# A graph network on one core: stores and copies on one queue, stages and halves in another order, and GpSimd's gathers ahead of its scatters

### Which function is being tuned?

```python
h = jnp.maximum(_layernorm(x, axis=-1), 0.0)
x = x + _L0_gnn_ref(h, ...)        # per edge: products of h[src] with edge_attr, four 64x64 weights,
                                   # a small net on the edge's length, then segment_sum over dst
h = jnp.maximum(_layernorm(x, axis=-1), 0.0)
Wh = jnp.einsum('nf,hfd->hnd', h, W)             # 8 heads of 32
e = leaky_relu(s1[:, src] + s2[:, dst], 0.2)     # s1, s2: Wh times a
ex = jnp.exp(e - segment_max(e, dst)[:, dst])
attn = ex / segment_sum(ex, dst)[:, dst]
x = x + segment_sum(attn[:, :, None] * Wh[:, src], dst)
```

### What was edited?

In the first loop the three stores move from ScalarE's queue to SyncE's, where each group has its stores and two of the 100 copies; VectorE takes the statistics of the sources ahead of the targets. In the second loop VectorE's order becomes logits, maxima, weights, quotients, found rows, rescaling, marked steps; weights and quotients are made in two halves, each with its own signal; TensorE's order changes, with the look-up cut in two and the last projections, the placed scores and the turned maxima behind the sums; the maxima are turned by six transposes of 40 partitions instead of six matmuls of 128; ScalarE's order follows; masks are loaded one group earlier; and GpSimd sends four gathers and then four scatters, where it sent them in turns.

```diff
 SyncE
-            for k in range(COPIES):
-                copy(k)
-            sp.wait_ge(factor_out, CHUNKS)
-            for j in range(3):
-                load_src(j)
+            for g in range(NG + 5):
+                if there(g):
+                    keep_rows(g)
+                for k in (2 * g, 2 * g + 1):
+                    if k < COPIES:
+                        copy(k)
+                if there(g - 2):
+                    keep_target(g - 2)
+                if there(g - 5):
+                    keep_normed(g - 5)
+                if g == CHUNKS:
+                    sp.wait_ge(factor_out, CHUNKS)
+                    for j in range(3):
+                        load_src(j)
...
-                if j >= 2 and there(j + 1):
-                    load_masks(j + 1)
...
+                if j >= 1 and there(j + 2):
+                    load_masks(j + 2)
 GpSimd
                 if there(j + 4):
                     wait_past(pool, turn_done, j * G)
                     pool.wait_ge(from_ready, j + 5)
+                    for u in range(G):
+                        gather(by_slot, io.h_rows, from_rows, j + 4, u, rows_in)
                 if there(j - 4):
-                    pool.wait_ge(result_ready, j - 3)
-                for u in range(G):
-                    if there(j + 4):
-                        gather(by_slot, io.h_rows, from_rows, j + 4, u, rows_in)
-                    if there(j - 4):
+                    for u in range(G):
+                        if u % 2 == 0:
+                            pool.wait_ge(result_ready, 2 * (j - 4) + u // 2 + 1)
                         scatter(j - 4, u)
 VectorE, first loop
+                if there(g + 2):
+                    source_stats(g + 2)
                 if there(g - 2):
                     targets(g - 2)
-                if there(g + 2):
-                    source_stats(g + 2)
 VectorE, second loop (weigh and quotients also in two halves of two tiles)
             for j in range(NG + 3):
+                if there(j - 1):
+                    logits(j - 1)
                 if there(j):
                     maxima(j)
+                if there(j - 1):
+                    weigh(j - 1)
+                if there(j - 3):
+                    quotients(j - 3)
                 if there(j + AHEAD):
                     find_rows(j + AHEAD, 7)
-                if there(j - 1):
-                    logits(j - 1)
-                    weigh(j - 1)
+                if there(j - 1) and j > 1:
+                    rescale(j - 1)
                 if there(j + AHEAD + 1):
                     mark_steps(nth_lookup(j + AHEAD + 1), GE)
-                if there(j - 3):
-                    quotients(j - 3)
-                if there(j - 1) and j > 1:
-                    rescale(j - 1)
 TensorE
-                pe.matmul(ps[:, 7, 0:SK], run_max[:, (j - 1) % R3, tile_cols(G - 1)], sh.ident[:, 0:SK], start=True, stop=True)
-                for u in range(G):
-                    pe.matmul(ps[:, 7, (1 + u) * SK:(2 + u) * SK], run_max[:, j % R3, tile_cols(u)], sh.ident[:, 0:SK], start=True, stop=True)
-                pe.matmul(ps[:, 7, (G + 1) * SK:(G + 2) * SK], run_max[:, j % R3, 0:1].broadcast_to([P, P]),
-                          sh.ident[:, 0:SK], start=True, stop=True).then_inc(tops_turned, 1)
+                before = run_max[0:SK, (j - 1) % R3, tile_cols(G - 1)]
+                first = run_max[0:SK, j % R3, 0:1].broadcast_to([SK, P])
+                blocks = [before] + [run_max[0:SK, j % R3, tile_cols(u)] for u in range(G)] + [first]
+                for k, block in enumerate(blocks):
+                    last = pe.transpose(ps[:, 7, k * SK:(k + 1) * SK], block, sh.ident[0:SK, 0:SK])
+                last.then_inc(tops_turned, 1)
...
                 for u in range(G):
                     if sums:
                         sum_weighted(j - 2, u)
-                    if turns and u < G - 1:
+                    if turns and u < 2:
                         turn(j + 1, u + 1)
+                        project(j + 1, u)
+                    if u == 2 and looks:
+                        wait_past(pe, tops_out, j)
+                        pe.wait_ge(next_ready, 1)
+                        look_up(nth_lookup(j + AHEAD), GE, 7, range(0, 2))
+                    if u == 3 and looks:
+                        look_up(nth_lookup(j + AHEAD), GE, 7, range(2, G))
                     if sums:
                         add_carried(j - 2, u)
-                    if turns:
-                        project(j + 1, u)
-                    if u == 1 and there(j + AHEAD):
-                        wait_past(pe, tops_out, j)
-                        pe.wait_ge(next_ready, 1)
-                        look_up(nth_lookup(j + AHEAD), GE, 7)
-                    if u == 2 and turns:
-                        place_scores(j + 1)
-                        turn_score(j + 1, 0)
-                        turn_score(j + 1, 1)
-                    if u == 3 and there(j):
-                        turn_maxima(j)
+                if turns:
+                    turn(j + 1, 3)
+                    project(j + 1, 2)
+                    project(j + 1, 3)
+                    place_scores(j + 1)
+                    turn_score(j + 1, 0)
+                    turn_score(j + 1, 1)
+                if there(j):
+                    turn_maxima(j)
 ScalarE, second loop
             def group(j):
                 sums, turns = there(j - 2), there(j + 1)
+                if there(j - 1):
+                    maxima_out(j - 1)
+                if turns:
+                    rows_out(j + 1, 0)
                 for u in range(G):
-                    if turns:
-                        if u == 0:
-                            rows_out(j + 1, 0)
-                        if u < G - 1:
-                            rows_out(j + 1, u + 1)
+                    if turns and u < 2:
+                        rows_out(j + 1, u + 1)
+                        projected(j + 1, u)
+                    if u == 0 and there(j - 1):
+                        exponentials(j - 1)
                     if sums:
                         totals_out(j - 2, u)
-                    if turns:
-                        projected(j + 1, u)
-                    if u == 0 and there(j - 1):
-                        maxima_out(j - 1)
-                    if u == 2 and there(j - 1):
-                        exponentials(j - 1)
+                if turns:
+                    rows_out(j + 1, 3)
+                    projected(j + 1, 2)
+                    projected(j + 1, 3)
```

More of the change, by code:

```diff
@@ L597, in load_kept, with keep_rows, keep_target, keep_normed @@
                 sp.dma_start(keep[:, slot], io.keep[j]).then_inc(kept_in[slot], 16)
+            def keep_rows(g):
+                sp.wait_ge(norm0.relu_done, (g + 1) * G)
+                sp.dma_start(by_edge(io.h_rows, g), rows[:, g % D]).then_inc(rows_kept[g % D], 16)
+            def keep_target(g):
+                sp.wait_ge(z_done, g + 1)
+                sp.wait_ge(prod_ready, g + 1)
+                sp.dma_start(io.keep[g], keep[:, g % D]).then_inc(stored[g % D], 16)
+            def keep_normed(g):
+                sp.wait_ge(normz.relu_done, (g + 1) * G)
+                sp.dma_start(by_edge(io.h_rows, NG + g), zh[:, g % 2]).then_inc(zh_kept[g % 2], 16)
             def load_src_row(n, of):
@@ L904, in weigh @@
                 out = weighted[:, j % 2]
-                dve.tensor_tensor(out[:, 0:G, :, 0:HID], wh[:, j % R3, :, :, 0:HID],
-                                  out[:, 0:G, :, HID:HW].broadcast_to([P, G, HEADS, HID]), ALU.mult).then_inc(weighted_ready, 1)
+                for h in range(2):
+                    two = slice(2 * h, 2 * h + 2)
+                    dve.tensor_tensor(out[:, two, :, 0:HID], wh[:, j % R3, two, :, 0:HID],
+                                      out[:, two, :, HID:HW].broadcast_to([P, 2, HEADS, HID]), ALU.mult).then_inc(weighted_ready, 1)
             def rescale(j):
@@ L915, in quotients @@
                 dve.wait_ge(total_out, (j + 1) * G)
-                wait_past(dve, result_ready, j)
+                wait_past(dve, result_ready, 2 * j)
                 dve.reciprocal(inv[:], total[:, j % R3, :, :, HID]).then_inc(result_step, 1)
[L918 to L921, removed]
+                dve.wait_ge(result_step, j * 3 + 1)
+                for h in range(2):
+                    two = slice(2 * h, 2 * h + 2)
+                    dve.tensor_tensor(shared_out[:, two].rearrange("p g (h d) -> p g h d", h=HEADS), total[:, j % R3, two, :, 0:HID],
+                                      inv[:, two].unsqueeze(3).broadcast_to([P, 2, HEADS, HID]), ALU.mult).then_inc(result_step, 1)
                 dve.wait_ge(kept_in[slot], 16 * (j // D + 1))
-                dve.tensor_tensor(target[slot], target[slot], shared_out[:], ALU.add).then_inc(result_ready, 1)
+                for h in range(2):
+                    two = slice(2 * h, 2 * h + 2)
+                    dve.wait_ge(result_step, j * 3 + 2 + h)
```

(30 more changed lines are left out.)

### Where does the old version spend its time?

One profiled execution on the slowest core, in us unless ns is written; L12 is line 12 of the kernel. 1 busy time (PEld: TensorE's weight loads), 2 busy tenths in 40 slices (PEclk: granted clock), 3 DMA queues, 4 the chain that ended last, 5 costly groups with the idle time before them and its releaser, 6 DMA issues.

```text
span 1503.2 us, 26798 instructions
## 1 busy us (share of the span) xinstructions
PE 1296.8 (86%) x8690; PEld 1168.9 (78%) x8690; DVE 1050.4 (70%) x3101; ACT 739.4 (49%) x1917; POOL 811.8 (54%) x799
## 2 busy tenths in 40 slices
PE   4788988889988888888995998889988898898993
PEld 2687988889988888888894887777877787787872
DVE  4767676676777778877843577777777776777774
ACT  4545554555566666666761444343434343344441
POOL 5655544545556566656212546555655665565644
PEclk9989798798898999999986999999999999999997
DMA  7989999996576667666555434444454555354441
GB/s 230 306 299 330 337 350 329 317 333 196 173 232 202 201 215 228 209 205 209 190 181 165 127 94 144 141 129 148 142 159 156 170 168 161 128 172 160 154 148 53
DMA packets 122094, 300.38 MB, mean 200 GB/s; under 512 B 20795, under 2 KB 73674, under 8 KB 120228
## 3 DMA queue, kind: packets, MB, share of 16 engines
q1 hardware_dynamic: 24290, 110.65, 22.3%
q0 software_dynamic: 37680, 95.10, 20.7%
q10 hardware_dynamic: 59986, 92.93, 17.3%
HBM read 190.35 MB, written 167.21 MB: 238 GB/s over the span
## 4 chain that ended last, share of the span: by engine, by line
PE 57%; DVE 15%; DMA 10%; issue 9%; ACT 3%; POOL 2%; SPq 1%; ACTq 1%; DVEq 0%; POOLq 0%
PE psum L1008 12%; PE psum L1024 8%; PE psum L1130 7%; DMA h_rows<-zh 7%; PE psum L1032 6%; PE psum L1059 5%; PE psum L1182 4%; PE psum L1048 3%; DMA scan_mask<-mask_rows 3%; DVE shared_out L919 3%; PE psum L1165 2%; PE psum L1039 2%; PE psum L1022 2%; DVE matched L850 2%; DVE lens_sb L840 2%
## 5 line engine op out<-in xcount | busy, mean ns | idle before, releaser
L650 POOL DMA_INDIRECT keep<-x,own_rows x196 | 218.8, 1116 | 265.1 <-ACT zh L1262 140.8
L650 POOL DMA_INDIRECT rows<-h_rows,from_rows x196 | 192.0, 980 | 258.2 <-DVE keep L923 137.7
L1008 PE MATMUL psum<-keep,prod 128*128 128x128 f32 x1568 | 244.7, 304 | 64.0 <-DVE prod L808 64.0
L1008 PEld LDWEIGHTS psum<-keep,prod 128*128 128x128 f32 x1568 | 211.7, 209 | 69.6 <-DVE prod L808 63.1
L655 POOL DMA_INDIRECT nodes<-keep,end_rows x196 | 204.2, 1042 | 82.9 <-issue 58.5
L650 POOL DMA_INDIRECT rows<-x,src_cols_sb x196 | 193.6, 988 | 76.7 <-issue 76.7
L1130 PE MATMUL psum<-w_c_sb,turned 128*128 128x264 f32 x784 | 210.5, 392 | 0.1
L1024 PE MATMUL psum<-w_b_sb,summed 128*128 128x64 f32 x1176 | 178.8, 293 | 0.0
L1130 PEld LDWEIGHTS psum<-w_c_sb,turned 128*128 128x128 f32 x784 | 150.6, 193 | 26.7 <-ACT turned L1353 1.0
L1024 PEld LDWEIGHTS psum<-w_b_sb,summed 128*128 128x128 f32 x1176 | 162.4, 209 | 0.0
L1353 ACT ACTIVATE turned<-psum 128x256 f32<-128x256 f32 x196 | 75.2, 384 | 176.3 <-PE psum L1122 176.2
(11 more groups left out here) (162 smaller groups left out, 2593.6 us busy)
## 6 DMA issues: line engine op xcount, KB each, us to landing
nodes<-x SPq DMA_DIRECT2D x100, 500.0 KB, 6.0
kept_rows<-keep ACTq DMA_DIRECT2D x49, 768.0 KB, 3.7
keep<-kept_rows SPq DMA_DIRECT2D x49, 768.0 KB, 4.6
h_rows<-rows ACTq DMA_DIRECT2D x49, 512.0 KB, 4.4
h_rows<-zh ACTq DMA_DIRECT2D x49, 512.0 KB, 4.2
lens_sb<-src_rows SPq DMA_DIRECT2D x49, 224.0 KB, 5.0
scan_mask<-mask_rows SPq DMA_DIRECT2D x49, 160.0 KB
rows<-x,src_cols_sb POOLq DMA_INDIRECT x196, 4.4
```

Of the source, the lines that this page charges most:

```text
L650: pool.indirect_dma_start(into[g % D][:, u], None, table, bass.IndirectOffsetOnAxis(ap=index[:, t:t + 1], axis=0)).then_inc(landed[g % D], 16)
L1008: last = pe.matmul(ps[:, u % 2, tile_cols(c)], prod[:, g % 2, u, tile_cols(c)], sel[g % D][:, u], start=(c == 0), stop=True, skip_group_ch ...
```

### How long did it take before?

| what | value |
|---|---|
| time, median of 3 runs | 1491.9 us (1487.81 to 1515.6) |
| the profiled execution | 1506.16 us, span 1503.2 us |
| PE busy | 1296.8 us (86%) |
| DVE busy | 1050.4 us (70%) |
| POOL busy | 811.8 us (54%) |
| ACT busy | 739.4 us (49%) |
| the chain that ended last | PE 57%, DVE 15%, DMA 10%, issue 9% |

### Did it help?

The edit saved 14.3% of the run time.

The changed kernel takes 1279.7 us (median of 4 runs, 1277.12 to 1284.8), the kernel before, measured beside it, 1498.38 us (median of 4 runs). The ratio is 0.8565, with a 95% interval of 0.8492 to 0.8638. That is faster than the range of the prediction, whose lower end was 1290 us.

A forecast was written before the change was run, and what follows sets the result against it. Both loops were held near TensorE's own work, losing time to waits and late transfers; 1492 less 75 (first loop) and 80 (second) is 1337, with contention 1345 us, range 1290 to 1425.

The forecast's parts named there:

- 75 us less in the first loop: First loop: about 13.2 us a group against a mean near 14.8, with copies spread and source statistics ahead of targets.
- 80 in the second: Second loop: 11.9 us a group instead of a 13.6 us period, 80 us less over 49 groups.
- 8 us added for contention: Whole kernel: some loss to contention makes the summed 1337 us into 1345.
- the step that failed: First loop: VectorE works through its wait for ScalarE's messages; about 13.2 us a group, some 75 us less.
- The feared end: First loop: stores queue behind copies, normed targets' buffers free late, ScalarE stalls 3 us a group; 1540 us, slower 0.03.
- TensorE's floor: Second loop: TensorE's busy time of 12.2 us a period falls by some 0.8 to about 11.4 us.
- the wait for the carry: Second loop: TensorE's 1.3 to 1.4 us wait a period, tackled by rescaling before the next quotients and more work between.
- the other step that failed: Second loop: GpSimd's order has slack of a group or more and adds nothing either way.

### Why was the prediction right in direction and too small?

It forecast 1345 us, as 75 us less in the first loop, 80 in the second, and 8 us added for contention. The kernel took 1279.7: in the profiles the first loop is 117 us shorter, the second 101, and the stretch between them 7.

**Main cause.** The change removes nearly all waits of TensorE in both loops and, in the first, with them the half-speed stretches of its clock, so that TensorE's own work sets the time: it is busy 99% in the early part of the first loop, 95% in its later part and 100% in the second, where before it had been busy 90% at a granted clock of 0.82 early in the first loop and 90% at 1.00 in the second. No single part does it. Undone alone, the statistics' place in VectorE's order costs 94 us, the place and pace of the stores and copies 63 us, GpSimd's order 32 us, the transposes for the maxima 30 us, and the carry's place in VectorE's order 8 us.

**First loop, the step that failed: two gains were treated as parts of one mean, and the cost of the clock was left out.** The prediction took 13.2 us a group; it measured 12.40 in the mean. From the second to the 24th group, where TensorE also makes the factors of the edges' lengths and the copies used to run, a group took 16.44 us before. With the stores and copies put back as before, and VectorE's new order kept, it took 15.54; with VectorE's old order, and the paced copies kept, 15.48; with both changed 12.67. Either alone saves not quite 1 us, both save 3.8. The windows of these 22 groups, in that order (length, then TensorE's busy us first, the granted clock third from the end):

```profile
54.50:416.20 361.70, 321.46 (x2234) 307.96 (x2233) 242.23 (x786) 197.99 (x532) 191.05 (x182) 0.84 0.86 297
...
53.80:395.60 341.80, 312.29 (x2246) 299.34 (x2245) 241.15 (x786) 198.39 (x533) 190.07 (x181) 0.87 0.90 315
...
52.50:393.00 340.50, 320.99 (x2239) 309.31 (x2238) 242.17 (x786) 197.95 (x531) 186.66 (x179) 0.83 0.75 248
...
53.50:332.20 278.70, 273.80 (x2248) 264.11 (x2248) 240.28 (x786) 199.27 (x533) 193.59 (x177) 0.99 0.92 302
```

TensorE stood idle 1.8, 1.3, 0.9 and 0.2 us a group in them, so 1.6 of the 3.8 us are waits that went. The clock can explain the rest: the share of it that was not granted is worth, as an upper estimate from the same windows, 2.6, 2.0, 2.6 and 0.1 us a group. The rows of the two half-changed kernels show stretches at 1.2 GHz of some 10 us and more, in which a tile's sums take about 2.05 us instead of 1.14, behind a wait of 4.4 us for a late store in the one, and in the other behind a wait of 1.1 us for VectorE that follows the small matmuls of the factors. So in these groups the clock keeps falling while one cause of waits is left, and stays at 2.4 GHz with both gone. A wait alone is not enough: in the later groups, which have no such small matmuls, TensorE waited up to 1.9 us a group at a clock of 1.00. Why the clock falls in the one place and not in the other, no run tests.

The Trainium skill, "TensorE: Matmul & The Clock Gate", section "Part 1: The HAM clock gate", says that the slow clock is the default and that activity lifts it. The trace agrees in the early groups, with 0.83 to 0.87 where TensorE idled 0.9 to 1.8 us a group and 0.99 where it idled 0.2.

In the later groups (the 30th to the 48th), where the clock was 0.99 to 1.00 throughout, the parts stand by themselves: VectorE's order alone takes a group from 13.6 us to 12.3, and the stores and copies do nothing. It is idle time of TensorE that went, 1.9 us a group before and 0.6 after. With 12.3 in these groups, the forecast's mean of 13.2 leaves some 14.1 for the early ones, which took 12.67: most of the error lies there.

**First loop, DMA.** The prediction held the slow early groups to be an effect of DMA busy 0.95, to be cured by spreading the copies to about 0.85. DMA is now busy 0.95 to 0.96 from 150 to 550 us, moving 313 to 323 GB/s, and no engine is held up by it for long: ScalarE waits 8.8 us in 250 us for the normed store. So it was not the load of the DMA engines in itself that cost time; what differs is the copies' share of it, 58 copies from 150 to 350 us before and 31 now, and with it how long the stores take (with the stores on ScalarE's queue, the rows' store took 11.6 us in the median beside unpaced copies and 6.9 beside paced ones). With the stores left on ScalarE's queue and only the copies paced, the kernel took 1298.0 us: the pacing is about 44 of the 63 us. The other 18 are the stores' place, and in the profile of that kernel most of this is one store of 12.06 us with a half-speed stretch behind it. The feared end, stores late behind copies on a shared queue, did not come.

**Second loop, the floor.** The prediction put TensorE's floor at 11.4 us and added half a us for VectorE's loop and small waits. The period is 11.31 us with nothing added. That the floor came out is partly luck. It was 12.2 us, from a busy share, less 0.8 for the transposes; with the matmuls put back TensorE, busy without a gap, has a period of 11.96, and the transposes take 0.65 off it. The blocks themselves shrank as forecast, from 1.26 to 0.49 us.

**Second loop, the carry.** That the wait for the carry would go was right; the reason was half right. With VectorE making the quotients ahead of the carry again the kernel took 1287.3 us, 8 us more, and TensorE waited only 0.2 us a group. So most of the wait is put down to TensorE's order, which now has its last turn, two projections, the placed scores and the turned maxima behind the sums, before it needs the carry. TensorE's order was not undone by itself in a run, so its share, about 1.1 of the 1.3 us a group of the old wait, is by subtraction.

**GpSimd, the other step that failed.** That its order has slack of a group or more and adds nothing either way was put down without a row, from a kernel in which GpSimd waited 3.4 us a period. With the period down to 11.31 us that slack is gone: in the profile after GpSimd's eight operations and their issue fill it, 8 x (1.10 + 0.30) = 11.2 us, and from 800 to 1200 us it waits for no engine. With the operations in turns they take 12.2 us, GpSimd becomes the engine that paces, and 32 of the gained us are lost (1311.8 us). A lead of several groups hides latency; it doesn't help an engine that has no time left in a period. It also means that a further cut of TensorE's work may gain nothing in this loop, unless GpSimd's operations get shorter too; no run tried it.

### What carries over to other kernels?

When waits of TensorE have two causes, removing one may show little, since the clock may still fall on the waits that are left: judge such parts together, and look at the granted clock of the stretch before giving up on one. Before forecasting a shorter period, divide every engine's work, issue gaps included, by the new period, not by the old one: an engine that was idle for a quarter of it may pace the next version. Copies that nothing waits for did best here when paced by the loop that they run beside; DMA was as busy as before, and the stores that the kernel needed came in time.

### What did the runs show of the hardware?

An indirect DMA's issue on GpSimd was taken to cost the same anywhere. In the profile after it takes 0.98 to 0.99 us while VectorE scans. From 800 to 1180 us the issues that overlap VectorE's weights (two TENSOR_TENSOR operations on 128x512) by more than 0.3 us take 1.28 to 1.61 us, and with the operations in turns up to 2.48. Two gathers of one period of the profile after that meet the weights and the quotients take 1.44 and 1.27 us:

```profile
1009.23 0.99 POOL L672 DMA_INDIRECT rows<-h_rows,from_rows  x1 [0.30 <-issue]
...
1010.45 1.26 DVE L929 TENSOR_TENSOR weighted<-wh,weighted 128x512 f32<-128x512 f32 x2
1010.52 1.44 POOL L672 DMA_INDIRECT rows<-h_rows,from_rows  x1 [0.30 <-issue]
...
1012.01 1.29 DVE L945 TENSOR_TENSOR shared_out<-total,inv 128x512 f32<-128x512 f32 x2
1012.26 1.27 POOL L672 DMA_INDIRECT rows<-h_rows,from_rows  x1 [0.30 <-issue]
1013.22 1.33 DVE L951 TENSOR_TENSOR keep<-keep,shared_out 128x512 f32<-128x512 f32 x2
1013.83 0.95 POOL L672 DMA_INDIRECT rows<-h_rows,from_rows  x1 [0.30 <-issue]
```

Running side by side is not enough, though. The last gather above takes 0.95 us beside the quotients' addition. In the kernel before, GpSimd stood waiting while VectorE made the quotients, but it met the weights, there one operation on 128x1024, and most of its issues were not longer for it (its gathers took 0.98 us in the mean):

```profile
1210.33 0.98 POOL L650 DMA_INDIRECT rows<-h_rows,from_rows  x1 [0.30 <-issue]
1210.49 1.23 DVE L905 TENSOR_TENSOR weighted<-wh,weighted 128x1024 f32<-128x1024 f32 x1 [0.34 <-ACT weighted L1380]
```

The Trainium skill, "GPSIMD Engine Reference", section "1. Specifications", says that GpSimd shares its SBUF interfaces with VectorE, with contention from VectorE's instructions in a 2-port perf mode or with two SBUF inputs. These rows agree in where the long issues lie, and the two gathers of 0.95 and 0.98 us beside such instructions show that it does not hit every issue. Why issues in turns meet them worse than issues in fours, and whether making the weights in halves lengthened the issues, was not tried.
